# Attention in units of two heads and 256 queries, with row-tiled scores and column-tiled values

**Profiler page.** One profiled execution on the slowest core, in us unless ns is written; L12 is line 12 of the kernel. 1 busy time (PEld: TensorE's weight loads), 2 busy tenths in 40 slices (PEclk: granted clock), 3 DMA queues, 4 the chain that ended last, 5 costly groups with the idle time before them and its releaser, 6 DMA issues.

```text
span 2075.0 us, 32399 instructions
## 1 busy us (share of the span) xinstructions
PE 1890.8 (91%) x9724; PEld 1560.6 (75%) x9725; DVE 1000.1 (48%) x1641; ACT 676.9 (33%) x1437; POOL 326.2 (16%) x410
## 2 busy tenths in 40 slices
PE   8998999998998999999489999499989998999992
PEld 3897787876886888888367777388868777898971
DVE  2233554555455444555244555534355554545665
ACT  1210322233323323343122332344433233334441
POOL 0000000000040222222110110400000061434430
PEclk9999999999999999999779999699999999999995
DMA  7000000001023443535710001000050004545566
GB/s 306 0 0 0 1 0 0 0 1 41 1 92 142 153 152 106 192 147 187 261 48 1 0 0 41 1 1 0 1 208 1 0 1 124 188 145 174 198 210 228
DMA packets 75302, 173.89 MB, mean 84 GB/s; under 512 B 16192, under 2 KB 22496, under 8 KB 69600
## 3 DMA queue, kind: packets, MB, share of 16 engines
q1 hardware_dynamic: 63968, 141.45, 19.1%
q0 software_dynamic: 11264, 31.53, 4.5%
HBM read 150.87 MB, written 22.08 MB: 83 GB/s over the span
## 4 chain that ended last, share of the span: by engine, by line
PE 80%; DVE 10%; DMA 3%; issue 3%; ACT 2%; POOL 1%; DVEq 1%; SPq 1%; ACTq 0%; POOLq 0%
PE PS L577 31%; PE PS L878 16%; PE PS L898 9%; PE PS L840 8%; PE PS L581 5%; PE PS L635 5%; PE PS L690 4%; DVE R L1277 2%; DMA WC<-in_e_gu 1%; DVE SC L1408 1%; PE PS L589 1%; DVE SC L1340 1%; DVE XL L1415 1%; DVE WE L1603 1%; DVE stat L1260 1%
## 5 line engine op out<-in xcount | busy, mean ns | idle before, releaser
L878 PE MATMUL PS<-WE,XE 128*128 128x512 f32 (+1 forms) x1944 | 401.2, 364 | 8.7 <-DVE WE L1603 7.3
L878 PEld LDWEIGHTS PS<-WE,XE 128*128 128x128 f32 x1944 | 343.3, 191 | 51.0 <-issue 9.5
L577 PE MATMUL PS<-XH,GU 128*128 128x512 f32 x864 | 280.9, 394 | 12.8 <-DVE XL L1415 9.6
L581 PE MATMUL PS<-CST,SC 128*128 128x128 f32 (+1 forms) x1213 | 181.9, 287 | 81.9 <-DVE SC L1306 33.8
L581 PEld LDWEIGHTS PS<-CST,SC 128*128 128x128 f32 (+1 forms) x1213 | 150.8, 151 | 114.1 <-issue 52.6
L898 PE MATMUL PS<-WE,XE 128*128 128x512 f32 (+1 forms) x855 | 213.7, 401 | 13.3 <-DVE WE L1603 7.5
L1603 DVE TENSOR_TENSOR WE<-WC,WE 128x704 fp32r<-128x704 f32 (+2 forms) x144 | 191.6, 1371 | 65.7 <-ACT WE L1113 43.3
L840 PE MATMUL PS<-DN,HID 128*128 128x512 f32 x840 | 202.3, 390 | 3.4 <-DVE HID L1587 3.2
L577 PEld LDWEIGHTS PS<-XH,GU 128*128 128x128 f32 x864 | 164.3, 190 | 49.0 <-DVE XL L1415 9.9
L898 PEld LDWEIGHTS PS<-WE,XE 128*128 128x128 f32 (+1 forms) x855 | 157.4, 190 | 46.8 <-DVE WE L1603 8.2
L840 PEld LDWEIGHTS PS<-DN,HID 128*128 128x128 f32 x840 | 157.3, 188 | 37.5 <-DVE HID L1587 5.0
(11 more groups left out here) (201 smaller groups left out, 2269.8 us busy)
## 6 DMA issues: line engine op xcount, KB each, us to landing
WC<-in_e_gu SPq DMA_DIRECT2D x16, 2048.0 KB, 8.7
WC<-in_e_gu SPq DMA_DIRECT2D x32, 704.0 KB, 4.3
WC<-in_e_d SPq DMA_DIRECT2D x16, 1024.0 KB, 7.2
WC<-in_e_d SPq DMA_DIRECT2D x16, 512.0 KB, 4.1
WAB<-ytok SPq DMA_DIRECT2D x8, 1024.0 KB, 12.2
WAB<-in_s_w SPq DMA_DIRECT2D x1, 5632.0 KB, 16.6
WAB<-in_base_gu SPq DMA_DIRECT2D x1, 4096.0 KB, 23.0
xrows<-SC SPq DMA_DIRECT2D x16, 256.0 KB, 2.6
```

The lines of the kernel that those rows point to most:

```text
L577: last = nc.tensor.matmul(out, lhsT, rhs, start=n == 0, stop=n == len(pairs) - 1)
L581: return nc.tensor.transpose(out, src, ident if ident_ is None else ident_)
L878: last = nc.tensor.matmul(PS[:, 2 * blk + part, 0:bw], lhsT, rhs, start=k == 0 and m == 0, stop=k == KC - 1 and m == 2)
```

**Timings so far.**

- time, median of 3: 2077.4 us (2076.6 to 2085.9)
- span of the profiled execution: 2075.0 us
- TensorE matmul busy: 1890.8 us (91%)
- VectorE busy: 1000.1 us (48%)
- ScalarE busy: 676.9 us (33%)
- GpSimd busy: 326.2 us (16%)
- chain that ended last, TensorE share: 80%
- of it line 577 (helper `product`) / 581 (helper `flip`) / 690 (scores): 31% / 5% / 4%

**Reference program.**

```python
# per image: S = 256, D = 512, H = 16, HD = 32, all float32
scores = jnp.einsum('bthd,bshd->bhts', q, k) * softmax_scale
attn = jax.nn.softmax(scores, axis=-1)
ctx = jnp.einsum('bhts,bshd->bthd', attn, v)
ctx = ctx.reshape(b, s, d)
return ctx @ out_w.T + out_b
...
# the second block
causal = jnp.tril(jnp.ones((s, s), dtype=bool))
scores = jnp.where(causal, scores, -jnp.inf)
w = jax.nn.softmax(scores / jnp.sqrt(HD), axis=-1)
```

**Modification.** A unit becomes two heads and all 256 queries. The score matmul contracts over the 32 rows of its own head, without the zeroed copies. The value matmul has the values as weights (128 x 32) and the flipped probabilities as the moving operand (256 columns), so that the context comes out transposed, in the 32 output partitions of its head. The sums are inverted, spread over 32 columns per head, transposed on TensorE, copied out of PSUM and multiplied into the transposed context, once per two units. The context transposes and ScalarE's copy of them are gone, and both projections of an image now stand between the units and the next image.

```diff
-        qz = WAB[:, 8192:12288].rearrange("p (g h n) -> p g h n", g=NG, h=HPG)
-        PR = SC[:, 0:2048].rearrange("p (u h n) -> p u h n", u=2, h=HPG)
-        PT = SC[:, 2048:3072].rearrange("p (s h j n) -> p s h j n", s=2, h=2, j=2)
-        ctxn = SC[:, 3072:3584]
-        ctxT = chunks(SC[:, 3584:4096])
+        qT = chunks(WAB[:, 8192:9216], NG)
+        ctxT = chunks(WAB[:, 9216:10240], NG)
+        PR = SC[:, 0:2048].rearrange("p (u h t n) -> p u h t n", u=2, h=2, t=2)
+        PT = SC[:, 2048:3072].rearrange("p (j h n) -> p j h n", j=2, h=2)
+        rb = SC[:, 3072:3328].rearrange("p (t h d) -> p t h d", t=2, h=HPG)
+        rbT = SC[:, 3328:3584]
...
                 def scores(b, n):
-                    t, g = n // NG, n % NG
+                    g = n // 2
                     if n == 0:
+
                         pe.wait_ge(s["qe"], HEAD + NG * b + NG)
+                        pe.wait_ge(s["ke"], HEAD + NG * b + 1)
+                    if n == 1:
                         pe.wait_ge(s["ke"], HEAD + NG * b + NG)
                     if n >= 2:
-                        pe.wait_ge(s["e"], HEAD + 2 * NG * b + n - 1)
-                    w = P * keys(causal_, t)
-                    for h in range(HPG):
-                        out = two_banks(n)[:, h, 0:w]
-                        last = nc.tensor.matmul(out, qz[:, g, h, P * t:P * t + P], kT[:, g, 0:w], start=True, stop=not causal_)
-                        if causal_:
-                            last = nc.tensor.matmul(out[:, P * t:P * t + P], identb[:, :], causalb[:, :], start=False, stop=True)
+                        pe.wait_ge(s["e"], HEAD + UNITS * b + n - 1)
+                    if causal_:
+
+                        for h in range(2):
+                            diagonal = score_banks(n)[:, h, :].rearrange("p (x n) -> p x n", n=P)[:, 0:4:3, :]
+                            nc.tensor.matmul(diagonal, identb[:, :], causalb[:, :].unsqueeze(1).to_broadcast([P, 2, P]),
+                                             start=True, stop=False, skip_group_check=True)
+                    for t in range(2):
+                        w = P * keys(causal_, t)
+                        for h in range(2):
+                            r = HD * (2 * (n % 2) + h)
+                            last = nc.tensor.matmul(score_banks(n)[:, h, PIX * t:PIX * t + w], qT[r:r + HD, g, P * t:P * t + P],
+                                                    kT[r:r + HD, g, 0:w], start=not causal_, stop=True, skip_group_check=causal_)
                     last.then_inc(s["s"], 1)
...
                 def flips(b, n):
-                    t = n // NG
-                    pe.wait_ge(s["e"], HEAD + 2 * NG * b + n + 1)
-                    for f in range(2):
+                    pe.wait_ge(s["e"], HEAD + UNITS * b + n + 1)
+                    for j in range(2):
                         if n == 0:
                             pe.wait_ge(s["ve"], HEAD + 2 * b + 2)
                         else:
-                            pe.wait_ge(s["pt"], HEAD + 4 * NG * b + 2 * n + f - 1)
-                        for hh in range(2):
-                            for j in range(keys(causal_, t)):
-                                last = flip(PS[:, 4 + f, PIX * hh + P * j:PIX * hh + P * j + P],
-                                            PR[:, n % 2, 2 * f + hh, P * j:P * j + P])
+                            pe.wait_ge(s["pt"], HEAD + 2 * UNITS * b + 2 * n + j - 1)
+                        for h in range(2):
+                            for t in range(2):
+                                if j < keys(causal_, t):
+                                    last = flip(PS[:, 4 + j, PIX * h + P * t:PIX * h + P * t + P], PR[:, n % 2, h, t, P * j:P * j + P])
                         last.then_inc(s["t"], 1)
+                def sums_flip(b, g, nxt):
+
+                    pe.wait_ge(s["rb"], HEAD + NG * b + g + 1)
+                    if g == 0:
+                        pe.wait_ge(s["res"], HEAD + 2 * b)
+                    elif nxt and g < 3:
+                        pe.wait_ge(s["xnt"], HEAD + 2 * b + 2 + g)
+                    else:
+                        pe.wait_ge(s["rbt"], HEAD + NG * b + g)
+                    for t in range(2):
+                        last = flip(PS[:, 7, P * t:P * t + P], rb[:, t, :, :].rearrange("p h d -> p (h d)"))
+                    last.then_inc(s["rbp"], 1)
+
                 def mixes(b, n):
-                    t, g = n // NG, n % NG
-                    if g == 0:
-                        pe.wait_ge(s["cn"], HEAD + 2 * b + t)
-                    for f in range(2):
-                        pe.wait_ge(s["pt"], HEAD + 4 * NG * b + 2 * n + f + 1)
-                        for hh in range(2):
-                            c = HD * (HPG * g + 2 * f + hh)
-                            last = product(PS[:, 6, c:c + HD], [(PT[:, f, hh, j, :], V[:, j, c:c + HD])
-                                                                for j in range(keys(causal_, t))])
-                    if g == NG - 1:
+                    g = n // 2
+                    if n % 2 == 0:
+                        pe.wait_ge(s["cn"], HEAD + NG * b + g)
+                    for j in range(2):
+                        pe.wait_ge(s["pt"], HEAD + 2 * UNITS * b + 2 * n + j + 1)
+                        q = P if causal_ and j else 0
+                        for h in range(2):
+                            r, c = HD * (2 * (n % 2) + h), HD * (2 * n + h)
+                            last = nc.tensor.matmul(PS[r:r + HD, 6, q:PIX], V[:, j, c:c + HD], PT[:, j, h, q:PIX], start=j == 0, stop=j == 1)
+                    if n % 2:
                         last.then_inc(s["ctx"], 1)
-                def context_flip(b, t, nxt):
-                    pe.wait_ge(s["cn"], HEAD + 2 * b + t + 1)
+                def project(b, t, nxt):
+                    pe.wait_ge(s["cn"], HEAD + NG * b + NG)
                     if t:
                         pe.wait_ge(s["res"], HEAD + 2 * b + 1)
                     elif nxt:
                         pe.wait_ge(s["xnt"], HEAD + 2 * b + 4)
                     else:
                         pe.wait_ge(s["res"], HEAD + 2 * b)
-                    for k in range(KC):
-                        last = flip(PS[:, 7, P * k:P * k + P], ctxn[:, P * k:P * k + P])
-                    last.then_inc(s["ct"], 1)
-
-                def project(b, t):
-                    pe.wait_ge(s["cte"], HEAD + 2 * b + t + 1)
-                    product(PS[:, 7, :], [(ctxT[:, k, :], A["o"](k)) for k in range(KC)]).then_inc(s["y"], 1)
+                    product(PS[:, 7, :], [(ctxT[:, k, P * t:P * t + P], A["o"](k)) for k in range(KC)]).then_inc(s["y"], 1)
...
                 def units(b, nxt):
-                    for n in range(2 * NG):
+                    for n in range(UNITS):
                         flips(b, n)
-                        if n + 2 < 2 * NG:
+                        if n + 2 < UNITS:
                             scores(b, n + 2)
                         mixes(b, n)
+                        if n % 2:
+                            sums_flip(b, n // 2, nxt)
                         if nxt and n in (2, 3):
                             rows_flip(b + 1, n - 2)
-                        if n == NG:
-                            context_flip(b, 0, nxt)
-                        if n == NG + 1:
-                            project(b, 0)
...
                     maps(b + 1, A["q"], 0)
-                    context_flip(b, 1, True)
+                    project(b, 0, True)
                     maps(b + 1, A["k"], 2)
                     values(b + 1)
                     scores(b + 1, 0)
                     scores(b + 1, 1)
-                    project(b, 1)
+                    project(b, 1, True)
                 b = b0 + B - 1
                 units(b, False)
-                context_flip(b, 1, False)
-                project(b, 1)
+                project(b, 0, False)
+                project(b, 1, False)
...
                 def exps(b, n):
-                    t = n // NG
-                    w = P * keys(causal_, t)
-                    act.wait_ge(s["nm"], HEAD + 2 * NG * b + n + 1)
-                    act.wait_ge(s["t"], HEAD + 4 * NG * b + max(0, 2 * n - 2))
-                    if n % NG == 0:
-                        act.wait_ge(s["cn"], HEAD + 2 * b)
-                    for h in range(HPG):
-                        c = HPG * n + h
-                        last = nc.scalar.activation(PR[:, n % 2, h, 0:w], two_banks(n)[:, h, 0:w], ACT.Exp,
-                                                    bias=nm[:, c:c + 1], scale=SCALE, accum_out=sums[:, c:c + 1])
+                    act.wait_ge(s["nm"], HEAD + UNITS * b + n + 1)
+                    act.wait_ge(s["t"], HEAD + 2 * UNITS * b + max(0, 2 * n - 2))
+                    if n == 0:
+                        act.wait_ge(s["rb"], HEAD + NG * b)
+                    for h in range(2):
+                        for t in range(2):
```

(127 more changed lines are left out.)

**Forecast.** TensorE was taken to bound the attention units, with VectorE the limit after the change. Gains of 32 us in units and 4 us between images, less 6 us in the causal attention, sum to 30 us: 2047 us, between 2012 and 2096.

**After the run.** The kernel now needs 1.0% more time.

The changed kernel took 2099.1 us (median of 4, 2095.1 to 2105.5) against 2077.4 us before: ratio 1.010, 95% interval 1.007 to 1.013. It is slower by 1.0%. The profiled execution has a span of 2093.2 us; before it was 2075.0 us.

The account below looks back on a forecast made before the run.

Parts of the forecast that it names:

- the price of the inversion: On VectorE, per two units: inversion, copy and product of 256 columns, about 0.42 us each, so 0.6 us a unit.
- The tiles overlapping: On TensorE in the attention units: neighbouring tiles overlap in part, scores and value products about 1.1 us each.
- the feared side: Tiles don't overlap, TensorE stays at 4.4 us a unit, draining adds 0.3 us: 2099 us; slower by over 0.5%: 0.20.
- VectorE as the limit: In the attention units VectorE becomes the limit: about 3.8 us instead of 4.34, 32 us over 64 units.
- 6 us aside: In the causal attention the shorter first half is lost to VectorE's extra instructions, taken as 6 us back.
- the projection only moves: Between the images: dropped context transposes and shorter query eviction save perhaps 4 us; moving the projection was given no cost.

**Why the prediction was wrong.**

**The main cause.** The time rose by 21.7 us because the change inverts the sums over 256 columns, 32 times at 1743 ns each, on VectorE, which had become the limit of the units: in two images of the first attention TensorE waited 18.2 us for VectorE, where it had waited 1.4 us before. With the inversion done on 8 columns and spread by a copy (192 + 319 ns), and everything else of the change kept, the kernel took 2048.5 us: 28.9 us below the 2077.4 us before, and 50.6 us below the 2099.1 us of the change.

**The step that failed** was the price of the inversion. The prediction forecast 2047 us and took "an inversion, a copy and a product of 256 columns each, about 0.42 us each by the nearest copy". The copy (423 ns) and the product (425 ns) came out so; the inversion took 1743 ns. The term was mis-sized by 1.32 us, 32 times 42 us, which alone lifts 2047 to 2089 us. The trace before had a better neighbour than a copy, the inversion of 16 sums at 245 ns:

```profile
L1345 DVE RECIPROCAL rinv<-sums 128x16 f32<-128x16 f32 x8 | 2.0, 245 | 0.0
```

A scaling of 4 columns took 170 ns there, so some 6 ns for each column more. Between 8 columns (192 ns) and 256 columns (1743 ns) the runs show 6.25 ns a column, against 1.0 ns for the copies between 256 and 512 columns (423 and 685 ns). The Trainium skill (VectorE: DVE Perf Modes, "First, the fixed hardware budget") says that the reciprocal is an iterative divide with a repeat count of 8; an estimate by it, eight times 1.0 ns for each of 256 columns, is 2.1 us. The measured factor is 6.1, and the measurement decides.

**What was not foreseen: the clock.** The prediction gave TensorE's clock no term. Waiting for VectorE, TensorE lost its granted clock in the causal attention: after two windows of 3 us in which it was busy for 1.66 and 0.84 us, it ran at 1.2 GHz for over 20 us in each of two images (mean granted clock 0.83, before 0.95 to 0.97). By two readings some 9 to 10 us of the loss go with the clock. With the inversion short, an image of the causal attention became 7.0 us shorter, 2.6 us more than the 4.4 us of VectorE work saved in it, which is 10 us over four images, while its clock rose to 0.92. And between the dense parts behind the two attentions 27.0 us went, where VectorE had 17.8 us less to do (16 times 1.11 us). Matmuls that nothing reads, put in TensorE's waits with the wide inversion kept, gave 2088.2 us, 10.9 us less than the changed kernel; between the profiled executions the stretch that holds the causal attention became 6.7 us shorter, and the first attention, whose code was the same, 4.0 us longer. The inversion is not the clock's only cause: with it short, TensorE still waited 2.84 us for a copy that VectorE did behind its work for the next image, and still fell to 1.2 GHz, for about 10 us of an image.

**The tiles overlapping was right, and better than forecast.** The forecast was 1.1 us each for scores and value products; they took 1.06 and 0.99 us, where the eight score records one after another had taken 1.73. Without waits TensorE needed 3.07 us a unit, where 3.5 us was forecast. Two units together, sixteen records on four row tiles, took 1.09 us, no longer than eight on two tiles. The Trainium skill (TensorEngine Tiling (Array Packing), "Key Properties") says that different tiles can run weight loads and matmuls in parallel; for the matmuls the trace agrees. So the feared side, tiles that do not overlap and a unit of 4.7 us with 2099 us in all, named the right time for a wrong reason: TensorE had 1.3 us a unit to spare and VectorE used it up.

**VectorE as the limit was right, its pace was not.** The prediction put a unit at 3.8 us instead of 4.34 once VectorE limits it. With the inversion short, the kernel took 2048.5 us, 1.5 us from the forecast of 2047, but the parts of the sum came out otherwise, so this nearness is in part luck. In the first attention six units with their scores took 25.6 us instead of 27.3, 0.3 us less a unit and not 0.5; another 2.4 us of the 4.0 to 4.1 us that an image gained came from the scores of its first two units (1.09 us instead of 3.45), which are computed between the images, where TensorE does not wait for VectorE. The short inversion with its copy and hand-over costs 0.63 us where 0.42 was assumed, 7 us over 32. The causal attention gained 1.0 to 1.3 us an image. From one dense part to the other that is 7.4 us, against 19.3 us up to the first dense part: 12 us less, where the prediction set 6 us aside.

**Left open.** The prediction put both projections between the images at nothing ("the projection only moves"). Before, one of them, 3.5 us, stood among the units. With the short inversion TensorE waits some 5 us an image among the units of the first attention, so a projection left there might lie in these waits; no run tried it.

**What to carry to other kernels.**

When a change moves the limit to another engine, price each new operation on that engine by the same operation in the trace, not by one of the same size: a 16-column inversion in the old trace was the hint. Do an expensive function on the few distinct values and broadcast the result with a copy, not the other way round. Where TensorE waits in a row for another engine, count on its clock as a second loss, and remove the wait first: here matmuls put in as filler took 10.9 us off while the wide inversion was there and added 12 us once it was short.

**What the runs showed of the hardware.**

Float32 matmuls on different row tiles ran side by side: sixteen records of 256 columns on four tiles of 32 rows took 1.09 us, eight on two tiles 1.06 us, and 1.09 and 1.07 us with the order of the heads changed. An inversion on VectorE cost 6.25 ns for each column of float32, a copy 1.0 ns. With 68 additional matmuls per image, the causal attention's granted clock rose from 0.83 to 0.98 and 0.93 in two images with the same wide inversion, which took 68.8 and 71.1 us instead of 71.7. Why the first attention's clock was 0.97 in one execution and 0.87 in another with the same code there was not found.
